# A 7x7 depthwise convolution on TensorE: from four products per channel to three, with halo copies

**Profile.** One profiled execution on the slowest core, in us unless ns is written; L12 is line 12 of the kernel. 1 busy time (PEld: TensorE's weight loads), 2 busy tenths in 40 slices (PEclk: granted clock), 3 DMA queues, 4 the chain that ended last, 5 costly groups with the idle time before them and its releaser, 6 DMA issues.

```text
span 767.2 us, 14529 instructions
## 1 busy us (share of the span) xinstructions
PE 721.9 (94%) x3339; PEld 443.1 (58%) x3339; DVE 617.2 (80%) x1062; ACT 494.7 (64%) x835; POOL 175.4 (23%) x107
## 2 busy tenths in 40 slices
PE   6789999989999989999999989999999998699995
PEld 6688888878888854444444434444344443356553
DVE  5875899999982467888888868888788787698887
ACT  5416666344444468777777757777677775387885
POOL 0000000000000002232232222322232325108995
PEclk9989999999999999999999999999999999599999
DMA  9795665645666622366566555656565666865997
GB/s 378 257 379 153 160 165 152 163 125 162 162 165 162 162 66 69 98 145 137 135 146 139 135 121 133 142 138 137 121 153 130 144 141 135 203 281 204 415 419 304
DMA packets 188218, 136.85 MB, mean 178 GB/s; under 512 B 146320, under 2 KB 146448, under 8 KB 186896
## 3 DMA queue, kind: packets, MB, share of 16 engines
q1 hardware_dynamic: 188176, 136.41, 62.9%
HBM read 102.57 MB, written 33.80 MB: 178 GB/s over the span
## 4 chain that ended last, share of the span: by engine, by line
PE 75%; DVE 14%; SPq 4%; issue 4%; DMA 2%; ACT 1%; DVEq 0%; ACTq 0%
PE bank_h L1206 17%; PE bank_h L1247 15%; PE bank_o L1279 15%; PE bank_h L1330 10%; PE bank_w L1272 8%; DVE arena L758 8%; PE bank_y L1237 4%; PE bank_t L1229 3%; SPq L374 2%; PE bank_w L1175 1%; DVE field L820 1%; DVE bank_h L1098 1%; DMA field<-in_xa 1%; DVE field L821 1%; SPq L363 1%
## 5 line engine op out<-in xcount | busy, mean ns | idle before, releaser
L541 POOL TENSOR_TENSOR arena<-t_var,half 128x8 f32<-128x8 f32 x64 | 105.6, 1650 | 543.9 <-DVE t_var L963 543.9
L1206 PE MATMUL bank_h<-field,arena 128*128 (+1 forms) x1024 | 222.5, 378 | 4.9 <-ACT arena L604 3.7
L1206 PEld LDWEIGHTS bank_h<-field,arena 128*128 128x128 f32 x1024 | 192.2, 188 | 34.3 <-issue 6.1
L658 ACT ACTIVATE arena<-bank_h,b_all 128x1024 f32<-128x1024 f32 x128 | 136.4, 1132 | 0.0
L601 ACT ACTIVATE field<-bank_h,dwb 128x256 f32 (+1 forms) x128 | 61.1, 477 | 110.4 <-PE bank_h L1206 108.0
L1247 PE MATMUL bank_h<-y_t,w_c 64*128 64x512 f32 x512 | 127.4, 616 | 0.8 <-ACT arena L658 0.8
L1279 PE MATMUL bank_o<-arena,w_s 128*64 128x512 f32 x512 | 124.0, 605 | 0.0
L758 DVE TENSOR_TENSOR arena<-arena 128x1024 f32<-128x1024 f32 (+5 forms) x95 | 86.7, 912 | 10.1 <-ACT arena L587 8.2
L1098 DVE SCALAR_TENSOR_TENSOR bank_h<-field,bn,bank_h 128x256 f32<-128x256 f32 (+1 forms) x188 | 77.3, 459 | 13.2 <-PE bank_h L1330 10.9
L1279 PEld LDWEIGHTS bank_o<-arena,w_s 128*64 128x64 f32 x512 | 31.1, 136 | 84.4 <-issue 84.4
L1024 DVE SCALAR_TENSOR_TENSOR arena<-bank_o,cols,arena 128x512 f32<-128x512 f32 x64 | 48.0, 750 | 37.4 <-PE bank_o L1279 36.3
(11 more groups left out here) (120 smaller groups left out, 765.0 us busy)
## 6 DMA issues: line engine op xcount, KB each, us to landing
arena<-in_taps SPq DMA_DIRECT2D x256, 137.0 KB, 2.9
arena<-in_x_blocks SPq DMA_DIRECT2D x64, 256.0 KB, 2.7
t_dram<-arena SPq DMA_DIRECT2D x64, 256.0 KB, 3.7
arena<-t_dram SPq DMA_DIRECT2D x32, 512.0 KB, 6.2
out<-arena SPq DMA_DIRECT2D x32, 512.0 KB, 7.1
arena<-r_dram SPq DMA_DIRECT2D x120, 128.0 KB, 2.9
field<-in_xa SPq DMA_DIRECT2D x6, 2080.0 KB, 15.9
field<-in_xa SPq DMA_DIRECT2D x4, 1040.0 KB, 8.0
```

What stands on the lines that cost most here:

```text
L541: pool.tensor_tensor(r, t_var[:, (k - 5) % 4, :].rearrange("p (t g) -> p t g", g=2), half[:].rearrange("p (t g) -> p t g", g=2), ALU.pow). ...
L658: nc.scalar.activation(hidden[:, kk % 2, q, :], bank_h[q][:], ACT.Gelu_apprx_tanh, bias=b1_all[:, q:q + 1]).then_inc(gelu_done, 1)
L1206: last = pe.matmul(conv_out[j], tap_ring[:, j, s * TAP_STEP:s * TAP_STEP + P], shifted(s)[:, 2 * m:2 * m + 2, c, 0:ROWS2], start=(s == 0), ...
```

**Starting point.**

| what | value |
|---|---|
| median of 3 runs | 765.3 us (765.17 to 767.39) |
| the profiled execution's own time | 768.99 us |
| span of its profile | 767.2 us |
| PE busy | 721.9 us (94%) |
| DVE busy | 617.2 us (80%) |
| ACT busy | 494.7 us (64%) |
| POOL busy | 175.4 us (23%) |
| DMA | 136.85 MB in 188218 packets, of which 146320 under 512 B |

**Reference program.**

```python
x = x + _L0_conv_ref(_ln_c(x), ...)   # _ln_c: mean and variance over the 64 channels
#   y = depthwise 7x7 convolution + dw_b; layernorm over channels; 64 -> 256, gelu, 256 -> 64; times ls
t = _to_tokens(x)                     # (4, 16384, 64): one token for each row and column
t = t + _L0_ffn_ref(_ln_t(t), ...)    # Wx, batch norm, then the scan over the tokens
#   def step(yt, wx_t): yt = sigmoid(wx_t + yt @ V.T)
x = _from_tokens(t, x)
```

**Patch.** Partitions now hold 16 columns x 8 rows, and the free dimension channel, image of the pair, four strips of columns, and 33 groups of eight rows. A channel of a pair is made from two matmuls over 128 partitions (two shifts of the row group) and a third over 96 partitions, whose moving operand is a halo: three columns on each side of every strip. The halo is copied from `field` by four SBUF-to-SBUF DMAs for every four channels, issued from GpSimd, into a ring of three groups. The taps come as one DMA of 128 x 384 per channel instead of two overlapping windows. x of pair 1 is issued by SyncE behind the first four taps, the small weights by GpSimd. Squares and channel sums are cut into other pieces, the squares' sum lies in PSUM, and the states and the stores of t take the new layout (1 KB runs in DRAM where there were 128 B).

```diff
-SLOT = ROWS2 + 2
+R_IN, F_IN = 8, 16
+R_OUT, F_OUT = T // R_IN, F // F_IN
+STRIP = R_OUT + 1
+SLOT = F_OUT * STRIP
 REGION = C * SLOT
-COLS = ROWS2 + 1
-ROW_SHIFTS = 4
-TAP_STEP = 2 * (F + K - 1)
-TAP_WIDTH = (ROW_SHIFTS - 1) * TAP_STEP + P
-TAP_ROW = TAP_WIDTH + 2 * F
+COLS = SLOT
+HALO_F = K // 2
+HALO = 2 * 2 * HALO_F * R_IN
+HALO_RUN = (F_OUT - 1) * STRIP - 1
+TAP_COLS = 3 * P
 TAP_RING = 4
+HALO_RING = 3
+CONV_TURN = HALO_RING * TAP_RING
...
-SQUARES = C // 4
+LOAD = 8
+LATE_LOAD = C // 4
+SQUARES = 4
 PIECES = C // SQUARES
+EARLY_SQUARES = 20
 CHUNK = 8
-CHUNK_FROM = [C, C, HALF, 0]
+BOTH = 2 * SLOT
+ON_TENSOR = (C - LOAD, C // 4)
...
-            return inner[:, 2 * m:2 * m + 2, step + s * STRETCH, 0:ROWS2]
+        STRIPS = STRETCH // F_IN
+        states = field[:].rearrange("p (m r f q) -> p m f r q", m=NP, r=R_IN, f=F_IN)
+        def states_at(m, s, strip, f):
+            at = (s * STRIPS + strip) * R_OUT
+            return states[:, m, f, :, at:at + R_OUT]
...
-            if n < 2 * PIECES and n % 3 == 2:
-                return early_square
-            return square1[:, n % 3 if n < 2 * PIECES else n % 2]
-        states = field[:, 1:1 + B * REGION].rearrange("p (m x q) -> p m x q", m=NP, q=SLOT)
-        steps_of = field[:, 1:1 + B * REGION].rearrange("p (x s k q) -> p k x s q", x=B, s=STREAMS, q=SLOT)
-        def add_states(eng, tile, k):
-            at = tile.rearrange("p (x s q) -> p x s q", x=B, s=STREAMS)
-            return eng.tensor_tensor(at, at, steps_of[:, k, :, :, 0:ROWS2], ALU.add)
+            if n < EARLY_SQUARES and n % 4 >= 2:
+                return early_square[n % 4 - 2]
+            return square1[:, n % 2]
...
+        def load_x(eng, m, start, channels, done):
+            at = start * BOTH
+            eng.dma_start(field[:, m * C * BOTH + at:m * C * BOTH + at + channels * BOTH],
+                          xa[m, :, at:at + channels * BOTH]).then_inc(done, 16)
+        def halo_copy(eng, side, shift, m, i, k):
+            source = (F_IN - HALO_F) * R_IN if side == 0 else 0
+            to = (2 * side + shift) * HALO_F * R_IN
+            to_at, at = (STRIP, shift) if side == 0 else (0, STRIP + shift)
+            slots_of = field[:].rearrange("p (m x q) -> p m x q", m=NP, q=SLOT)
+            return eng.dma_start(halo[to:to + HALO_F * R_IN, k, :, to_at:to_at + HALO_RUN],
+                                 slots_of[source:source + HALO_F * R_IN, m, bass.ds(2 * i, 2 * TAP_RING),
+                                          at:at + HALO_RUN])
         block = ctx.enter_context(nc.Block())
 
         @block.sync
         def _(sp):
-            def load_x(b, start, channels, done):
-                at = start * SLOT
-                sp.dma_start(field[:, bass.ds(b * REGION + at, channels * SLOT)],
-                             xa[b, :, at:at + channels * SLOT]).then_inc(done, 16)
-            for piece in range(PIECES):
-                load_x(0, piece * SQUARES, SQUARES, x_first_in[piece])
-            for h in range(2):
-                load_x(1, h * HALF, HALF, x_in[2 + h])
+            for piece in range(C // LOAD):
+                load_x(sp, 0, piece * LOAD, LOAD, x_first_in[piece])
 
             def load_taps(k, c, slot):
                 if past(k, TAP_RING):
                     sp.wait_ge(conv_done, k - TAP_RING + 1)
-                for e in range(2):
-                    sp.dma_start(tap_ring[e * F:(e + 1) * F, slot, :], tap_windows[c, e]).then_inc(taps_in[slot], 16)
+                sp.dma_start(tap_ring[:, slot, :], taps[c]).then_inc(taps_in[slot], 16)
 
             for c in range(TAP_RING):
                 load_taps(c, c, c)
-            sp.dma_start(dwb[:], dw_b.partition_broadcast(P)).then_inc(bias_in, 16)
-            for g in range(2):
-                half_p = slice(g * C, (g + 1) * C)
-                sp.dma_start(w1_raw[half_p, :], w1t).then_inc(weights_in, 16)
-                sp.dma_start(wt_raw[half_p, :], wt).then_inc(weights_in, 16)
-                for col, v in ((lng_col, ln_g), (lnb_col, ln_b), (b2_col, b2), (ls_col, ls), (gamma_col, gamma),
-                               (beta_col, beta)):
-                    sp.dma_start(col[half_p, :], v.rearrange("(p a) -> p a", a=1)).then_inc(weights_in, 16)
-            sp.dma_start(w2_raw, w2t.rearrange("(q p) c -> p q c", p=P)).then_inc(weights_in, 16)
-            sp.dma_start(ls_row, ls.partition_broadcast(P)).then_inc(weights_in, 16)
-            for q in range(2):
-                sp.dma_start(b1_col[:, q:q + 1], b1[q * P:(q + 1) * P].rearrange("(p a) -> p a", a=1)).then_inc(
-                    weights_in, 16)
-            sp.wait_ge(zeroed, 1)
-            for g in range(2):
-                sp.dma_start(v_diag[g * H:(g + 1) * H, g * H:(g + 1) * H], vt).then_inc(v_in, 16)
-            for b in range(2, B):
-                for h in range(2):
-                    load_x(b, h * HALF, HALF, x_in[2 * b + h])
+            for k in range(C // LATE_LOAD):
+                load_x(sp, 1, k * LATE_LOAD, LATE_LOAD, x_in[k])
             with rolled(sp, TAP_RING, C, TAP_RING) as i:
                 for k in range(TAP_RING):
...
-                m, t2 = block_cols(n)
                 if piece == 0:
                     sp.wait_ge(t_collected, n + C_BLOCKS)
-                e, s, part = piece // 4, piece // 2 % 2, piece % 2
-                k_at = part * STRETCH // 2
-                at = e * F + s * STRETCH + k_at
-                sp.dma_start(t_rows[m * 2 + e, s, :, k_at:k_at + STRETCH // 2, bass.ds(t2, C_ROWS)],
-                             collected[:, half, at:at + STRETCH // 2, :]).then_inc(t_stored[half], 16)
+                k_at = half * F_IN + 2 * piece
+                at = 2 * R_IN * piece
+                sp.dma_start(t_dram[k_at:k_at + 2, :, bass.ds(chain_col(n), ROWS_COLS)].rearrange("k p q -> p k q"),
+                             collected[:, half, at:at + 2 * R_IN, :].rearrange("p (k x) q -> p k (x q)", k=2)
+                             ).then_inc(t_stored[half], 16)
...
+            pool.wait_ge(x_first_in[C // LOAD - 1], 16)
+            pool.dma_start(dwb[:], dw_b.partition_broadcast(P)).then_inc(bias_in, 16)
...
+            def load_halo(m, i, k):
+                first = i + m * C
+                pool.wait_ge(normed1, first + TAP_RING)
+                if past(first, CONV_TURN):
+                    pool.wait_ge(conv_done, first - (CONV_TURN - TAP_RING))
+                for side in range(2):
+                    for shift in range(2):
+                        halo_copy(pool, side, shift, m, i, k % HALO_RING).then_inc(halo_in[k % HALO_RING], 16)
+            for k in range(5):
+                load_halo(0, k * TAP_RING, k)
+            with rolled(pool, 5 * TAP_RING, 14 * TAP_RING, CONV_TURN) as i:
+                for k in range(5, 5 + HALO_RING):
+                    load_halo(0, i + (k - 5) * TAP_RING, k)
+            for k in range(14, 16):
+                load_halo(0, k * TAP_RING, k)
+            with rolled(pool, 0, 15 * TAP_RING, CONV_TURN) as i:
+                for k in range(16, 16 + HALO_RING):
+                    load_halo(1, i + (k - 16) * TAP_RING, k)
+            load_halo(1, 15 * TAP_RING, 31)
...
+            def square_x(n):
+                m, piece = divmod(n, PIECES)
+                act.wait_ge(x_in[piece // (PIECES // 4)] if m else x_first_in[piece // 2], 16)
+                reused(act, square_summed, n, 4 if n < EARLY_SQUARES + 2 else 2)
+                nc.scalar.activation(square_at(n), flat(inner[:, m, piece * SQUARES:(piece + 1) * SQUARES]),
                                      ACT.Square).then_inc(squared1, 1)
...
+            def sum_x(start, end):
+                chunks = [flat(inner[:, 1, c:c + SQUARES]) for c in range(start, end, SQUARES)]
+                dve.wait_ge(x_in[(end - 1) // LATE_LOAD], 16)
+                if start == ON_TENSOR[1]:
+                    dve.wait_ge(x_in[start // LATE_LOAD], 16)
+                    link(add(x_chunk, chunks[0], chunks[1]))
+                    chunks = chunks[2:]
+                for chunk in chunks:
                     link(add(x_chunk, x_chunk, chunk))
-                link(add(x_chunk[:, 0:4], x_chunk[:, 0:4], x_chunk[:, 4:8]))
+                if end == C:
+                    link(add(x_chunk[:, 0:2], x_chunk[:, 0:2], x_chunk[:, 2:4]))
+                    link(add(sum1_b, x_chunk[:, 0], x_chunk[:, 1]))
+                    dve.wait_ge(x_summed, 2)
+                    link(add(sum1_b, sum1_b, x_sum[1]))
+                    link(dve.tensor_scalar(sum1_b, sum1_b, 1.0 / C, None, ALU.mult))
+            def sum_x_rest():
+                at = flat(inner[:, 0, ON_TENSOR[0]:C])
+                dve.wait_ge(x_first_in[C // LOAD - 1], 16)
+                link(add(x_chunk, at[:, 0:4], at[:, 4:8]))
                 link(add(x_chunk[:, 0:2], x_chunk[:, 0:2], x_chunk[:, 2:4]))
-                link(add(s, x_chunk[:, 0, :], x_chunk[:, 1, :]))
-                if b == 2:
-                    dve.wait_ge(x_summed, 3)
```

(210 more changed lines are left out.)

355 lines of the change are left out of this document (187 added, 168 removed).

**Outcome.** About level: a run takes 0.3% less time than it did.

| | before | after |
|---|---|---|
| median, 18 runs each, side by side | 766.13 us (763.08 to 768.14) | 763.96 us (759.69 to 766.24) |
| ratio | | 0.997, 95% interval 0.9955 to 0.9984 |
| span of the profile | 767.2 us | 763.5 us |
| PE busy | 721.9 us | 681.6 us |
| DVE busy | 617.2 us | 621.4 us |

The kernel is faster by 0.3%, 2 us where 36 were forecast. TensorE lost 40 us of busy time, and almost none of it came off the end.

What follows compares the result with a forecast made beforehand. TensorE and VectorE were both taken to bind the convolution; VectorE's 199 us from near 40 us, plus 3 to 5 us of stalls, start the blocks near 243 us instead of 280, some 36 us less: 730 us, range 714 to 775.

Steps and rivals of the forecast that it cites:

- 36 were forecast: Whole kernel: the blocks start near 243 us instead of 280, a gain of some 36 us.
- TensorE would need 1.30 us a channel: Convolution: one matmul of four goes, so a channel takes 1.30 us and 128 channels 166 us instead of 222.
- this makes 173 us: Convolution on TensorE: 173 us with the sums of x of pair 1 included; that alone would give about 50 us.
- VectorE's 199 us of work: From the normalisation's start: about 75 us of passes, 76 of channel sums, about 48 of squares, reductions and variances.
- Its division: Of VectorE's 199 us, some 26 us lie behind the last normalisation; from near 40 us it is through at about 239.
- The stalls, estimated at 3 to 5 us: Convolution stage: stalls of 3 to 5 us on top of the work, so the blocks start near 243 us.
- what follows the last pass of the normalisation: End of the convolution: TensorE follows the last normalisation by some 14 us and is through at about 225 us.
- The strongest way to the other side: GpSimd's halo copies take over 2.2 us each, 32 groups 282 us, kernel about 785 us; slower had chance 0.19.
- My price of 1.65 us: Halo copies at a small GpSimd operation's 1.65 us: 6.6 us a group, 32 groups 211 us, gain still about 25 us.
- the blocks and the scan would keep their times: Behind the convolution: the blocks and the scan keep their instructions and sizes.

**Why the prediction was wrong.**

**The main cause.** Three products in place of four took 40 us off TensorE's busy time, but the convolution stage did not follow, because VectorE, with hardly less work than before, sets its pace behind the first groups of channels, and it stood idle for 34 us where 3 to 5 were forecast. The last pass of the normalisation ended 4.9 us later than before the change (228.3 us against 223.4); only behind it was time gained. The projections start 9.5 us earlier where 36 were forecast, and 5.8 us of that were lost again before the end. Two runs show which engine it is. Leaving 18.9 us out of VectorE's work took 14.1 us off the kernel with the change; leaving 55 us more out of TensorE's took 9.4 us off. The measured 764.0 us lies inside the stated 714 to 775, but not by the mechanism that was told.

**That TensorE would need 1.30 us a channel was right, that this makes 173 us was not.** It makes most channels in 1.30 us, but was busy for 190.3 us. After a wait it works at a lower clock for a while: its granted clock averages 0.90 over the stage, where it was 0.99. That this alone would not decide was right.

**VectorE's 199 us of work was right in sum.** It was busy for 193.3 us from the first pass of the normalisation (38.2 us, forecast 40) to the last sum before the projections. Its division was not: 31.1 us of it lie behind the last pass of the normalisation, where 26 were forecast.

**The stalls, estimated at 3 to 5 us, were the step that failed.** They measured 33.6 us (226.9 less 193.3), 27.8 of them before the last pass of the normalisation ends and 5.8 behind it, so VectorE was through at 265.1 us and not at 243. I took a full engine in the middle of the old stage as a sign that it would be full throughout. The trace of the kernel before already said otherwise: there VectorE waited 10.3 us for its first channels, at the same place, and 26 us more behind the last pass of the normalisation. Two waits make 20 of the 34 us:

- 10.3 us, as TensorE could not start before 53.7 us. Before the change it started at 48.4 us and needed 1.73 us a channel, and the wait was as long: what the shorter products won here, the later start lost. The first four halo copies, issued from 41.6 us on, shared the DMA engines with the 8.6 MB of x of pair 1 and needed 9.5 to 9.9 us instead of the 3.2 us of the median copy. With two quarters of that load issued later they needed 2.3 to 2.7 us, TensorE started at 46.1 us, the wait fell to 3.0 us and the kernel took 758.75 us, 5.2 less.
- 9.7 us behind the first eight channels, which was 2.2 us before the change. TensorE makes its 7.1 us of sums of x of pair 1 before the next eight channels, which take 10.4 us, while VectorE has only 8.6 us of work between. With 0.43 us less of matmul a channel it still was 7.3 us. That the sums' place is the cause was not run by itself.

The load of x could not simply be moved to take them away. With x of pair 1 issued even later the first wait was 3.2 us and the second still 9.6, but the third grew from 2.9 to 10.5 us and a fourth of 7.4 us came, since the loads then stood ahead of the taps in SyncE's queue, and the kernel took 766.7 us. So the place of x of pair 1, right behind the first taps, costs some 7 us of the first wait and spares the later ones.

**A second step was too short: what follows the last pass of the normalisation.** TensorE was to follow it by some 14 us and the projections by 30. (The old ones start at 279.2 us; the 282.5 us taken from the chain of waits is a later product.) TensorE's last product ended 40 us behind it and the projections came after 42.2 us, 5.4 of them after VectorE was through, a handover that I had put at nothing. In the runs with x of pair 1 a little later, with no halo copies, without pair 1's multiplication, and with two products in place of three, this last part still took 39.4 to 40.3 us.

**The strongest way to the other side, halo copies of over 2.2 us each, did not come.** An issue took 0.62 us of GpSimd, 2.5 us for a group of four against 5.2 us of matmuls, beside a VectorE that was 97% busy. My price of 1.65 us, from another GpSimd operation, was too high by a factor of 2.7. Without any halo copy or wait for one the kernel took 752.3 us: 11.6 us for all 128, of which VectorE's first wait is 6.7. The time given for that way, 785 us, did not fit its own terms either: copies for 282 us from 43 us on end at 325 us, 45 us behind the old start of the projections, which makes some 810 us.

**That the blocks and the scan would keep their times failed by 5 us.** The scan starts 8.6 us earlier and the span ends 3.7 us earlier. GpSimd's 30 output additions take 69.5 us in place of 64.8, start to end, so they now outlast the scan, and the first of VectorE's two, which come right behind the scan, ends only after them: both together take 5.9 us where they took 2.4. Why GpSimd's are slower is open; with 14 of the 30 reading runs of 128 states in place of 32, in a single run, these still took 2.31 us each. Another 2.0 us go at the very end, where GpSimd's closing drain takes 2.03 us instead of 0.05.

**What to carry to other kernels.**

When a change relieves one of two engines that are both near full, price the other one's waits and not only its work: a full engine in the middle of a stage says nothing of its start and its end. The waits that it has there in the old trace, here 10.3 us at the start and 26 us at the end, are what the change can take away: those at the start stayed, as TensorE's start did not move forward, and only those at the end shrank, to 6 us. A small copy that the first product needs should not be due while a large load fills the DMA engines; and a load that is moved back to make room for it must not stand ahead of other small loads in the same queue. Where two engines share a last job, see which one is still running when the other begins.

**What the runs showed of the hardware.**

- A DMA issued from GpSimd with 73.5 KB between partitions of SBUF occupied it for 0.62 us in each of 128 cases, whether VectorE was busy or not, and took 3.2 us to land (median), but 5.3 to 9.9 us (median 8.6) beside the load of x. The Trainium skill, "DMA: Bandwidth & Descriptors", Queues, rings and completion order, says that each DMA engine takes turns between the queues it has work for, packet by packet. The trace agrees: from 41 to 46 us SyncE's queue moved 125 packets and GpSimd's 124, though the first carried 1.84 MB and the second 0.05 MB. A copy of small packets so gets few bytes through beside a load of large ones; none landed before the last quarter of x.
- VectorE's addition of two SBUF operands took 1.21 us alone and 4.76 us when GpSimd's additions ran beside it; it ended 1.1 us after GpSimd's last one. In the kernel before, GpSimd was done 1.5 us before VectorE began, and both of VectorE's took 1.22 us.

```profile
L356 DVE TENSOR_TENSOR arena<-arena,field x2: 1210/2986/4761, 750.7 to 755.4; 128x1024 f32<-128x1024 f32 x2
```

  The Trainium skill, "SBUF — State Buffer", Who interferes with whom, says that a VectorE instruction with two SBUF inputs contends with a GpSimd instruction that reads SBUF. The trace agrees.
- After 19.9 us without work TensorE came back at the lower of its two clocks: the granted clock was 0.50 from 54 to 58 us, which is the 1.2 GHz level, and 1.00 from 60 to 100 us. The shift products of the first two channels took 2.05 and 1.91 us where later ones took 1.03 us, and the first three channels 6.8 us where three at full clock take 3.9. The same came back after its wait of 6.0 us at 239.6 us (2.07 and 1.91 us, clock 0.50 from 246 to 250 us). A late start so costs more than its length.
- GpSimd's last instruction, a drain, took 2.03 us in the kernel with the change and 0.05 us in the kernel before, in which GpSimd issued no DMA. It was 1.95 us with all halo copies left out, where GpSimd still issued the loads of the small weights. The span ends right behind it. That issuing DMAs from GpSimd is the cause was not run by itself.
